# Gram products three or four banks later, x1's low half before the sum beside it, and half of the last rectifications on VectorE

## The chip, the cores and the metric

The kernel runs on one core of a Trainium2 chip. The metric is the device time in microseconds of one execution. Each kernel is executed several times, and the median counts.

## What is computed

The reference is a recommender tower. 512 samples each pick 40 rows of 16 numbers from 40 tables (`e`, 512 x 40 x 16). Three layers of a compressed interaction network follow, and a small multilayer perceptron ends it:

```python
x = e; outputs = []
for k in (k0, k1, k2):                       # 128 x 40 x 40, then 128 x 128 x 40 twice
    x = einsum('bhd,bmd,ohm->bod', x, e, k)
    outputs.append(sum(x, axis=-1))
z = concatenate(outputs, axis=1)             # 512 x 384
h = concatenate([z, dense_ctx], axis=1)      # 512 x 400
h = maximum(h @ W_top1 + b_top1, 0)          # 512 columns
h = maximum(h @ W_top2 + b_top2, 0)          # 256 columns
y = h @ W_top3
```

## The kernel before

The 512 samples are cut into 16 groups of 32. A group has 32 x 16 = 512 columns (sample, d), which are four tiles of 128. Everything around a group is written out by hand as a program for each engine, and the place of each piece is given by a bank number q from 0 to 39.

The second layer fills most of the time. For tile j (0 to 3) of group g, TensorE multiplies the tile of x1 (high and low halves, for precision) with k1 in ten banks of 512 columns, q = 10j to 10j + 9. `bank(g, q)` (L303) makes three passes (L317, L318, L319) into one of five PSUM buffers `ps_y`. A bank is read either by VectorE or by ScalarE: in even tiles ten banks alternate S V S V..., in odd tiles they go S V S S V S S V S V. VectorE (`macs`, L461) makes four multiply-adds into `sums`. ScalarE (`scale_bank`, L553) makes four scalings, of a tile's first two S banks into `sums`, and of the others into a ring `scaled`, from which GpSimd adds them to `sums` (L726). I call these adds slots: 14 in a group, three in even tiles and four in odd ones. Behind each of the first six slots GpSimd also issues the gathers (L701) for the group after next, eleven in all.

TensorE must not overwrite a buffer before its reader is done with it, which is a wait of bank q on the reader of bank q - 5:

```python
gf, qf = (g, q - YR) if q >= YR else (g - 1, q - YR + NQ)
if gf >= 0 and OWNER[qf] == "V":
    pe.wait_ge(mac_done, (gf * NV + RANK[qf] + 1) * MB)
```

When a tile is summed, VectorE reduces it (`reduce_x2`, L476, L482) at q = 10j + 6 of the tile after it, once GpSimd has made that tile's adds. Then TensorE forms the tile's Gram product with the blocks of e (`gram_block`, L321, L328) into the one buffer `ps_tail`, and ScalarE copies it out (`gram_out`, L601, L609). In ScalarE's program this copy stands two banks behind the place of the product. `GRAM[g]` is the list of the pairs (q, tile): in an ordinary group the third and fourth tile of the group before at 0 and 10, and the group's own first and second tile at 20 and 30. `ps_tail` also takes the transposed e of the next group (`x0_blocks`, L331, L341), at q = 5 (in groups 0 and 9 at q = 9), and before it writes there it waits until the last Gram product has been copied out:

```python
if grams:
    pe.wait_ge(gram_ready, grams)
```

Beside the banks runs the first layer of the next group. VectorE makes seven products at q = 15, 17, ..., 27 (`product`, L503), TensorE multiplies them at q = 20, 22, ..., 32 (`pair_matmul`, L300) into `ps_x1`, ScalarE takes the high half (`x1_high`, L599) and VectorE the low half (`x1_low`, L508). Bank 0 of the next group waits for the low half. `z0_sum` (L513) stands at q = 38.

The third layer and the perceptron run once for each half of the batch: for the first half spread over groups 8 (`TURN`) and 9, for the second half behind the last bank, in the tail. The perceptron's first layer (`mlp1_dense` to `mlp1_z2`, L354 to L369) goes there to four banks (`ps_h1`), each rectified by ScalarE (`relu1`, L628). The second layer (`mlp2`, L386) starts when all four are rectified, puts both of its outputs into `ps_z`, and ScalarE rectifies both (`relu2`, L634). `mlp3` (L393) follows, and the copy out of y (L639). Group 15's products of Gram number 62 and 63 also stand behind the last bank.

SP issues the loads in the order of the groups. It waits for `gram_full` of the last product of a group before it lays the blocks of the group after next (`lay_blocks`).

Of the kernel before, what the change touches and what calls it, by code (L numbers as in the profile page):

```python
# [6 lines left out]
P = 128  # L7
GB = 32
G = B // GB
KB = P // D  # L10
DG = GB // KB
# [10 lines left out]
YR = 5  # L22
# [13 lines left out]
HT = NT // 2  # L36
HB = B // 2
# [14 lines left out]
PROD_Q = (15, 17, 19, 21, 23, 25, 27)  # L52
PAIR_Q = tuple(q + 5 for q in PROD_Q)
FIRST_Q = 12
X1_HIGH_Q, X1_LOW_Q, Z0_Q = 34, 36, 38
REDUCE_Q = 6

TURN = HALF
X0B_Q = [9 if g in (0, TURN + 1) else 5 for g in range(G)]
GRAM = [((0, DG * g - 2), (10, DG * g - 1), (20, DG * g), (30, DG * g + 1)) for g in range(G)]  # L60
GRAM[0] = ((20, 0), (30, 1))
GRAM[TURN] = ((0, HT - 2), (10, HT - 1))
GRAM[TURN + 1] = ((1, HT), (4, HT + 1), (7, HT + 2), (12, HT + 3), (20, HT + 4), (30, HT + 5))
LAYER3_Q, LAYER3_STEPS = 13, 27
IN_SBUF = (0, TURN + 1, TURN + 2)
IN_PSUM = tuple(L for L in range(G) if L not in IN_SBUF)
# [5 lines left out]
O1, O2 = F1 // P, F2 // P  # L72
# [6 lines left out]
ALU = mybir.AluOpType  # L79
ACT = mybir.ActivationFunctionType  # L80
# [3 lines left out]
def build(nc, ids, base, table, dense_t, k0a, k0b, k1, k2, w1, w1d, b1, w2, b2, w3, ident_in, mask_in, select_in, out):  # L84
    with ExitStack() as ctx:
        def sb(name, shape, dt=F32):
            return ctx.enter_context(nc.sbuf_tensor(name, shape, dt))

        def sem(name):
            return ctx.enter_context(nc.semaphore(name))  # L90
# [7 lines left out]
        w2_sb = sb("w2_sb", [P, O1, F2])  # L98
        w3_sb = sb("w3_sb", [P, O2])
        b1_sb = sb("b1_sb", [P, O1])  # L100
        b2_sb = sb("b2_sb", [P, O2])
# [23 lines left out]
        h1_sb = sb("h1_sb", [P, O1, HB])  # L125
        h2_sb = sb("h2_sb", [P, O2, HB])
# [7 lines left out]
        ps_y, ps_x1, ps_tail, ps_z = ps[0:YR], ps[YR], ps[YR + 1], ps[YR + 2]  # L134
# [43 lines left out]
        z2_ready = sem("z2_ready")  # L178
        h1_full = sem("h1_full")
        h1_ready = sem("h1_ready")  # L180
        h2_full = sem("h2_full")
        h2_ready = sem("h2_ready")
        y_full = sem("y_full")
        y_ready = sem("y_ready")

# [1 line left out]
        x0_runs = x0_t[:].rearrange("m s (b d) -> m s b d", d=D)  # L187
        row_runs = rows_in[:].rearrange("p s (t d) -> p s t d", d=D)
        ps_h1 = (ps_x1, *ps_y[0:O1 - 1])

        block = ctx.enter_context(nc.Block())

# [88 lines left out]
        def _(pe):  # L281
# [21 lines left out]
            def bank(g, q):  # L303
                j, n = q // NB, q % NB
                if q == 0:
                    pe.wait_ge(x1l_ready, g + 1)
                if g == 0 and j == 0:
                    pe.wait_ge(k1l_ready, n + 1)
# [3 lines that stand above are left out]
                elif gf >= 0:  # L312
                    pe.wait_ge(scaled_ready, gf * NS + RANK[qf] + 1)
                y, full = ps_y[q % YR], yv_full if OWNER[q] == "V" else ys_full
                hi, lo = x1_hi[:, g % XR, j * P:(j + 1) * P], x1_lo[:, g % XR, j * P:(j + 1) * P]
                ks = slice(n * COLS, (n + 1) * COLS)
                pe.matmul(y[:], hi, k1_hi[:, ks], start=True, stop=False)  # L317
                pe.matmul(y[:], hi, k1_lo[:, ks], start=False, stop=False)  # L318
                pe.matmul(y[:], lo, k1_hi[:, ks], start=False, stop=True).then_inc(full, 1)  # L319
# [62 lines left out]
            def mlp2(h, o):  # L382
                if o == 0:
                    pe.wait_ge(h1_ready, (h + 1) * O1)
                for i in range(O1):
                    ins = pe.matmul(ps_z[:, o * HB:(o + 1) * HB], w2_sb[:, i, o * P:(o + 1) * P],  # L386
                                    h1_sb[:, i, :], start=(i == 0), stop=(i == O1 - 1))
                ins.then_inc(h2_full, 1)

            def mlp3(h):  # L390
                pe.wait_ge(h2_ready, (h + 1) * O2)
                for i in range(O2):
                    ins = pe.matmul(ps_z[0:1, 0:HB], w3_sb[:, i:i + 1], h2_sb[:, i, :],  # L393
                                    start=(i == 0), stop=(i == O2 - 1))
                ins.then_inc(y_full, 1)
# [17 lines left out]
            for g in range(G):  # L413
                x0_groups = g + 1
                for q in range(NQ):
                    bank(g, q)
                    if g == 0 and q == PICK_Q:
                        pick_x0(1, ps_z)
                    if g + 1 < G and q in PAIR_Q:
                        pair_matmul(g + 1, PAIR_Q.index(q))  # L420
                    if g + 1 < G and q == X0B_Q[g]:
                        x0_blocks(g + 1, grams)
                        x0_groups = g + 2
                    for at, n in GRAM[g]:
                        if at == q:
                            gram_block(n, x0_groups)
                            grams = n + 1
                    if g == TURN and 0 <= q - LAYER3_Q < LAYER3_STEPS:
                        if q == LAYER3_Q:
                            pe.wait_ge(late_in, 16 * 8)  # L430
                        a = q - LAYER3_Q
                        layer3(0, a * M // LAYER3_STEPS, (a + 1) * M // LAYER3_STEPS)
                    if g == TURN + 1:
                        for o in range(O1):
                            if q == MLP1_Q[o // 2][o % 2]:
                                mlp1(0, o)
                        if q in MLP2_Q:
                            mlp2(0, MLP2_Q.index(q))
                        if q == MLP3_Q:
                            mlp3(0)  # L440
            gram_block(NT - 2, G)
            for o in range(O1):
                if o == 1:
# [9 lines left out]
                mlp1_z1(1, o, ps_h1[o][:, 0:HB])  # L453
            for o in range(O1):
                mlp1_z2(1, o, ps_h1[o][:, 0:HB])
            for o in range(O2):
                mlp2(1, o)
            mlp3(1)

        @block.vector  # L460
        def _(dve):  # L461
# [14 lines left out]
            def reduce_x2(n):  # L476
                g, j = n // DG, n % DG
                dve.wait_ge(mac_done, (g * NV + V_AT[j + 1]) * MB)
                dve.wait_ge(pool_added, g * NADD + ADD_AT[j + 1])
                if n >= X2R:  # L480
                    dve.wait_ge(gram_full, n - X2R + 1)
                dve.tensor_reduce(x2_k[:, n % X2R, :], sums[:, n % NJ].rearrange("p s o -> p o s"),  # L482
                                  AX.X, ALU.add).then_inc(x2_ready, 1)
# [52 lines left out]
            for g in range(G):  # L536
                dve.wait_ge(x0g_ready, g + 1)
                for q in range(NQ):
# [8 lines left out]
                    if g + 1 < G and q == Z0_Q:  # L547
                        z0_sum(g + 1)
            reduce_x2(NT - 1)

        @block.scalar
        def _(act):
# [74 lines left out]
                    act.wait_ge(h2_full, h * O2)  # L627
                act.activation(h1_sb[:, o, :], src, ACT.Relu, bias=b1_sb[:, o:o + 1]).then_inc(h1_ready, 1)  # L628

            def relu2(h, o):  # L630
                act.wait_ge(h2_full, (h + 1) * O2)
                if h and o == 0:
                    act.wait_ge(y_full, h)
                act.activation(h2_sb[:, o, :], ps_z[:, o * HB:(o + 1) * HB], ACT.Relu,  # L634
                               bias=b2_sb[:, o:o + 1]).then_inc(h2_ready, 1)

            def y_out(h):
# [14 lines left out]
            for g in range(G):  # L652
                act.wait_ge(x0g_ready, g + 1)
                for q in range(NQ):
                    if OWNER[q] == "S":
                        scale_bank(g, q)
                    if g == 0 and q == PICK_Q + 1:
                        x0_out(1, ps_z)
                    if g + 1 < G and q == X0B_Q[g] + 2:
                        x0g_out(g + 1)  # L660
                    for at, n in GRAM[g]:
                        if at + 2 == q:
                            gram_out(n)
                    if g + 1 < G and q == X1_HIGH_Q:
                        x1_high(g + 1)
                    if g + 1 in IN_PSUM and q == FIRST_Q:
                        first_out(g + 1)
                    if g == TURN and q == LAYER3_Q:
                        z1_out(0)
                    if g == TURN and q == NQ - 1:  # L670
                        act.wait_ge(late_in, 16 * 8)
                        z2_out(0)
                    if g == TURN + 1 and q in RELU1_Q:
                        for o in (2 * RELU1_Q.index(q), 2 * RELU1_Q.index(q) + 1):
                            relu1(0, o, ps_z[:, o % 2 * HB:(o % 2 + 1) * HB], o // 2 * 2 + 1)
                    if g == TURN + 1 and q == RELU2_Q:
                        for o in range(O2):
                            relu2(0, o)
                    if g == TURN + 1 and q == Y_Q:
                        y_out(0)  # L680
            gram_out(NT - 2)
            gram_out(NT - 1)
            z1_out(1)
            z2_out(1)
            for o in range(O1):
                relu1(1, o, ps_h1[o][:, 0:HB], o)
            for o in range(O2):
                relu2(1, o)
            y_out(1)

        @block.gpsimd
# [95 lines left out]
```

## Time and profile before

| | us |
|---|---|
| median of three executions | 713.47 (713.31 to 713.76) |
| the profiled execution, whole | 713.96 |
| its span in the trace | 712.0 |
| TensorE busy | 667.6 |
| VectorE, ScalarE, GpSimd busy | 531.9, 441.0, 466.4 |

The median is of unprofiled executions. The durations below come from the profiled one: its span is 712.0 us, and 1.96 us more lie around the span. TensorE's busy time overlaps from one matmul to the next, so the distance between the starts of two passes tells more than their durations.

### The profile page before, as it was taken

How to read it: one execution, taken by the hardware profiler on the slowest of the kernel's cores; microseconds unless marked ns; L12 is line 12 of the kernel's file. 1: busy time of each engine (PE TensorE's matmuls, PEld its weight loads, DVE VectorE, ACT ScalarE, POOL GpSimd, SP SyncE). 2: the span in 40 equal slices, each digit the busy share in tenths (PEclk: the TensorE clock that was granted, in tenths of full speed). 3: DMA queues.
4: the chain of work that ended last, by engine and by line, in shares of the span. 5: the costliest groups of instructions: out<-in, count | busy, mean ns of one | idle time of the engine just before them, and what ended most of it. 6: DMA issues, size and time to landing. Idle time of an engine off the chain costs nothing.

```text
span 712.0 us, 10301 instructions
## 1 busy us (share of the span) xinstructions
PE 667.6 (94%) x2645; PEld 485.5 (68%) x2645; DVE 531.9 (75%) x1373; ACT 441.0 (62%) x1540; POOL 466.4 (66%) x406
## 2 busy tenths in 40 slices
PE   0899999999999999999999989999999999999998
PEld 0576767767676767676777766776767676767776
DVE  2567879798787878787964658878878787989910
ACT  1275857667676758586743555776767685858801
POOL 5768685868687777868582474486877777545610
PEclk9999999999999999999999999999999999999999
DMA  7232246332322222222223002223222122210000
GB/s 227 48 83 53 77 134 187 92 84 50 81 51 49 59 51 81 49 78 53 82 50 85 1 18 49 71 50 85 49 72 50 38 82 50 70 46 2 0 1 0
DMA packets 54762, 45.20 MB, mean 63 GB/s; under 512 B 35129, under 2 KB 37809, under 8 KB 54449
## 3 DMA queue, kind: packets, MB, share of 16 engines
q1 hardware_dynamic: 48659, 39.75, 20.1%
q0 software_dynamic: 5632, 1.33, 2.2%
q10 hardware_dynamic: 414, 3.48, 1.5%
q8 instruction: 21, 0.34, 0.2%
q14 instruction: 36, 0.29, 0.1%
HBM read 9.31 MB, written 0.00 MB: 13 GB/s over the span
## 4 chain that ended last, share of the span: by engine, by line
PE 38%; POOL 32%; issue 13%; DVE 11%; ACT 5%; DMA 1%; POOLq 0%; SPq 0%; ACTq 0%; DVEq 0%
POOL rows_in L701 20%; POOL sums L726 13%; PE ps_y L317 8%; PE ps_y L319 7%; PE ps_y L318 7%; DVE x_k L482 7%; PE ps_z L348 5%; PE ps_x L300 4%; PE ps_tail L328 4%; DVE sums L473 2%; ACT scaled L567 2%; ACT sums L567 2%; DVE x_lo L508 1%; PE ps_z L386 1%; DVE prod L503 1%
## 5 line engine op out<-in xcount | busy, mean ns | idle before, releaser
L726 POOL TENSOR_TENSOR sums<-sums,scaled 128x512 f32<-128x512 f32 x224 | 288.7, 1292 | 163.0 <-ACT scaled L567 151.3
L473 DVE SCALAR_TENSOR_TENSOR sums<-ps_y,x_g,sums 128x128 f32<-128x128 f32 x1152 | 318.7, 341 | 81.0 <-PE ps_y L319 74.0
L317 PE MATMUL ps_y<-k_hi,x_hi 128*128 128x512 f32 x640 | 305.2, 477 | 5.2 <-DVE x_lo L508 5.2
L567 ACT ACTIVATE scaled<-ps_y,x_g 128x128 f32<-128x128 f32 x896 | 248.1, 403 | 84.5 <-PE ps_y L319 82.6
L319 PE MATMUL ps_y<-k_hi,x_lo 128*128 128x512 f32 x640 | 252.9, 395 | 0.0
L318 PE MATMUL ps_y<-k_lo,x_hi 128*128 128x512 f32 x640 | 252.6, 395 | 0.0
L567 ACT ACTIVATE sums<-ps_y,x_g 128x128 f32<-128x128 f32 x512 | 148.0, 385 | 125.2 <-PE ps_y L319 114.1
L701 POOL DMA_INDIRECT rows_in<-table,idx x176 | 176.8, 1005 | 43.0 <-issue 30.0
L482 DVE TENSOR_REDUCE x_k<-sums 128x128 f32<-128x1024 f32 x64 | 127.3, 1989 | 44.8 <-issue 38.1
L317 PEld LDWEIGHTS ps_y<-k_hi,x_hi 128*128 128x128 f32 x640 | 120.2, 188 | 56.1 <-issue 16.9
L318 PEld LDWEIGHTS ps_y<-k_lo,x_hi 128*128 128x128 f32 x640 | 120.5, 188 | 43.0 <-issue 16.4
L319 PEld LDWEIGHTS ps_y<-k_hi,x_lo 128*128 128x128 f32 x640 | 120.3, 188 | 29.2
L300 PE MATMUL ps_x<-prod,pairs 120*128 120x512 f32 x224 | 114.3, 593 | 0.1
L503 DVE TENSOR_TENSOR prod<-second,ps_z 120x512 f32<-120x512 f32 x91 | 61.1, 672 | 0.0
L328 PE MATMUL ps_tail<-blocks,x_k 128*128 128x328 f32 x128 | 47.6, 454 | 11.3 <-DVE x_k L482 11.1
L300 PEld LDWEIGHTS ps_x<-prod,pairs 120*128 120x128 f32 x224 | 42.0, 189 | 12.3 <-DVE prod L503 2.9
L328 PEld LDWEIGHTS ps_tail<-blocks,x_k 128*128 128x128 f32 x128 | 23.4, 191 | 32.7 <-DVE x_k L482 21.1
L348 PE MATMUL ps_z<-gram,k_sb 128*128 128x256 f32 x160 | 39.2, 380 | 1.6 <-ACT gram L609 1.6
L348 PEld LDWEIGHTS ps_z<-gram,k_sb 128*128 128x128 f32 x160 | 30.1, 189 | 10.8 <-issue 6.3
L609 ACT ACTIVATE gram<-ps_tail 128x328 f32<-128x328 f32 x64 | 29.5, 461 | 6.1 <-PE ps_tail L328 6.1
L400 PE MATMUL ps_y<-k_hi 128*128 128x512 f32 x9 | 3.9, 611 | 20.6 <-ACT k_hi L645 20.6
L400 PEld LDWEIGHTS ps_y<-k_hi 128*128 128x128 f32 x9 | 2.8, 327 | 21.2 <-ACT k_hi L645 20.6
(64 smaller groups left out, 160.5 us busy)
## 6 DMA issues: line engine op xcount, KB each, us to landing
second<-x_t SPq DMA_DIRECT2D x108, 240.0 KB, 3.3
first<-x_t SPq DMA_DIRECT2D x45, 80.0 KB
rows_in<-table,idx POOLq DMA_INDIRECT x176, 2.4
gram<-k ACTq DMA_DIRECT2D x1, 2560.0 KB, 14.2
k_sb<-k SPq DMA_DIRECT2D x1, 2560.0 KB, 10.0
x_t<-x_t SPq DMA_DIRECT2D x28, 80.0 KB
blocks<-x_g SPq DMA_DIRECT2D x128, 10.0 KB
x_t<-rows_in SPq DMA_DIRECT2D x28, 27.5 KB
```

The lines of the kernel that those rows point to most:

```text
L300: pe.matmul(ps_x1[:], pairs[:, t * H:(t + 1) * H], prod[:, t % PR, :], start=(t == 0), stop=(t == NPAIR - 1)).then_inc(pair_mm, 1)
L317: pe.matmul(y[:], hi, k1_hi[:, ks], start=True, stop=False)
L318: pe.matmul(y[:], hi, k1_lo[:, ks], start=False, stop=False)
L319: pe.matmul(y[:], lo, k1_hi[:, ks], start=False, stop=True).then_inc(full, 1)
L328: pe.matmul(ps_tail[:, 0:GW], x2_k[:, n % X2R, :], blocks[:, g % 2, k, :], start=True, stop=True).then_inc(gram_full, 1)
L348: ins = pe.matmul(ps_z[:, 0:HB], k2_sb[:, m * H:(m + 1) * H], gram[:, m, :], start=(m == 0), stop=(m == M - 1))
L473: dve.scalar_tensor_tensor(out=acc, in0=y, scalar=s, in1=acc, op0=ALU.mult, op1=ALU.add).then_inc(mac_done, 1)
L482: dve.tensor_reduce(x2_k[:, n % X2R, :], sums[:, n % NJ].rearrange("p s o -> p o s"), AX.X, ALU.add).then_inc(x2_ready, 1)
L503: dve.tensor_tensor(prod[:, t % PR, :], src, ps_z[0:ROWS, :] if L in IN_PSUM else first[:], ALU.mult).then_inc(prod_ready, 1)
L567: ins = act.activation(dst[:, i * H:(i + 1) * H], ps_y[q % YR][:, i * H:(i + 1) * H], ACT.Copy, scale=x0_g[:, g % GR * DG + j, n * MB + i: ...
L701: pool.indirect_dma_start(rows_in[0:n, g % 2, t * D:(t + 1) * D], None, table, bass.IndirectOffsetOnAxis(ap=idx[0:n, c:c + 1], axis=0)).th ...
L726: pool.tensor_tensor(dst, dst, scaled[:, add % SR, :], ALU.add).then_inc(pool_added, 1)
```

## The change

The Gram products move from q = 0, 10, 20, 30 to 3, 13, 23, 34 in ordinary groups, and by two to four banks in the others where they move at all. Their copies on ScalarE move with them, since they stand two banks behind. `X1_HIGH_Q` goes from 34 to 33 and `X1_LOW_Q` from 36 to 34, by which the low half comes ahead of the reduction at q = 36 on VectorE. In the tail VectorE makes the rectifications of outputs 1 and 3 of the first layer and of output 1 of the second. The second layer goes there input by input, each waiting for its own rectification, with its outputs in two banks (`ps_h2`) of their own.

```diff
-X1_HIGH_Q, X1_LOW_Q, Z0_Q = 34, 36, 38
+X1_HIGH_Q, X1_LOW_Q, Z0_Q = 33, 34, 38
...
-GRAM = [((0, DG * g - 2), (10, DG * g - 1), (20, DG * g), (30, DG * g + 1)) for g in range(G)]
-GRAM[0] = ((20, 0), (30, 1))
-GRAM[TURN] = ((0, HT - 2), (10, HT - 1))
-GRAM[TURN + 1] = ((1, HT), (4, HT + 1), (7, HT + 2), (12, HT + 3), (20, HT + 4), (30, HT + 5))
+GRAM = [((3, DG * g - 2), (13, DG * g - 1), (23, DG * g), (34, DG * g + 1)) for g in range(G)]
+GRAM[0] = ((23, 0), (34, 1))
+GRAM[TURN] = ((3, HT - 2), (10, HT - 1))
+GRAM[TURN + 1] = ((1, HT), (4, HT + 1), (7, HT + 2), (14, HT + 3), (23, HT + 4), (34, HT + 5))
...
+        ps_h2 = (ps_y[YR - 2], ps_y[YR - 1])
...
-            for o in range(O2):
-                mlp2(1, o)
-            mlp3(1)
+            for i in range(O1):
+                if i % 2 == 0:
+                    pe.wait_ge(h1_ready, O1 + i // 2 + 1)
+                else:
+                    pe.wait_ge(h1_odd_ready, i // 2 + 1)
+                for o in range(O2):
+                    ins = pe.matmul(ps_h2[o][:, 0:HB], w2_sb[:, i, o * P:(o + 1) * P], h1_sb[:, i, :],
+                                    start=(i == 0), stop=(i == O1 - 1))
+                    if i == O1 - 1:
+                        ins.then_inc(h2_full, 1)
+            pe.wait_ge(h2_odd_ready, 1)
+            mlp3(1, O2 + 1)
...
             reduce_x2(NT - 1)
+            for o in range(1, O1, 2):
+                dve.wait_ge(h1_full, O1 + o + 1)
+                dve.wait_ge(h2_full, O2)
+                dve.tensor_scalar(h1_sb[:, o, :], ps_h1[o][:, 0:HB], b1_sb[:, o:o + 1], 0.0, ALU.add,
+                                  ALU.max).then_inc(h1_odd_ready, 1)
+            dve.wait_ge(h2_full, 2 * O2)
+            dve.wait_ge(y_full, 1)
+            dve.tensor_scalar(h2_sb[:, 1, :], ps_h2[1][:, 0:HB], b2_sb[:, 1:2], 0.0, ALU.add,
+                              ALU.max).then_inc(h2_odd_ready, 1)
...
-            for o in range(O1):
+            for o in range(0, O1, 2):
                 relu1(1, o, ps_h1[o][:, 0:HB], o)
-            for o in range(O2):
-                relu2(1, o)
+            relu2(1, 0, ps_h2[0][:, 0:HB], 0)
```

## Rows read from the trace of the kernel before

**Rows 1.** The page's first part: busy time, share of the span, instructions.

```profile
PE 667.6 (94%) x2645; PEld 485.5 (68%) x2645; DVE 531.9 (75%) x1373; ACT 441.0 (62%) x1540; POOL 466.4 (66%) x406
```

**Rows 2.** TensorE's waits: us in total, times, longest us.

```profile
PE ps_tail L328 <- DVE x_k L482: 11.1, 12, 1.3
PE ps_y L317 <- DVE x_lo L508: 5.2, 15, 1.4
```

**Rows 3.** Timeline of TensorE, banks 30 to 32 of group 4: start, us, idle before.

```profile
219.60 1.02 PE L300 MATMUL ps_x<-prod,pairs 120*128 120x512 f32 x2
221.53 0.82 PE L328 MATMUL ps_tail<-blocks,x_k 128*128 128x328 f32 x2 [0.91 <-DVE x_k L482]
...
223.12 0.40 PE L318 MATMUL ps_y<-k_lo,x_hi 128*128 128x512 f32 x1
```

**Rows 4.** Timeline of GpSimd, group 4: slot 0, then slots 6 to 9.

```profile
196.87 1.29 POOL L726 TENSOR_TENSOR sums<-sums,scaled 128x512 f32<-128x512 f32 x1 [3.11 <-ACT scaled L567]
198.34 0.99 POOL L701 DMA_INDIRECT rows_in<-table,idx  x1 [0.17 <-POOL sums L726]
...
218.16 5.39 POOL L726 TENSOR_TENSOR sums<-sums,scaled 128x512 f32<-128x512 f32 x4
```

**Rows 5.** Timeline of VectorE, second half of group 4.

```profile
219.56 1.92 DVE L482 TENSOR_REDUCE x_k<-sums 128x128 f32<-128x1024 f32 x1 [3.25 <-issue]
221.40 1.11 DVE L473 SCALAR_TENSOR_TENSOR sums<-ps_y,x_g,sums 128x128 f32<-128x128 f32 x4
...
229.04 0.69 DVE L508 TENSOR_TENSOR x_lo<-ps_x,x_hi 128x512 fp32r<-128x512 f32 x1
```

**Rows 6.** Timeline of ScalarE, group 4: copy of the Gram product, bank 4, bank 6.

```profile
195.27 0.46 ACT L609 ACTIVATE gram<-ps_tail 128x328 f32<-128x328 f32 x1
195.66 1.14 ACT L567 ACTIVATE scaled<-ps_y,x_g 128x128 f32<-128x128 f32 x4
197.62 1.14 ACT L567 ACTIVATE scaled<-ps_y,x_g 128x128 f32<-128x128 f32 x4 [0.82 <-PE ps_y L319]
```

**Rows 7.** Timeline of TensorE: bank 39 of group 4, then banks 0 to 5 of group 5.

```profile
228.89 0.39 PE L318 MATMUL ps_y<-k_lo,x_hi 128*128 128x512 f32 x1
...
230.12 0.39 PE L318 MATMUL ps_y<-k_lo,x_hi 128*128 128x512 f32 x1
...
231.38 0.39 PE L318 MATMUL ps_y<-k_lo,x_hi 128*128 128x512 f32 x1
...
233.48 0.39 PE L318 MATMUL ps_y<-k_lo,x_hi 128*128 128x512 f32 x1
...
234.74 0.44 PE L341 MATMUL ps_tail<-ident,x_t 40*128 40x40 f32 x4
```

**Rows 8.** Timeline of ScalarE at the end of group 15 and in the tail.

```profile
671.25 0.46 ACT L609 ACTIVATE gram<-ps_tail 128x328 f32<-128x328 f32 x1
671.57 4.26 ACT L567 ACTIVATE scaled<-ps_y,x_g 128x128 f32<-128x128 f32 x16
...
682.28 0.44 ACT L609 ACTIVATE gram<-ps_tail 128x328 f32<-128x328 f32 x1 [6.12 <-PE ps_tail L328]
```

**Rows 9.** Timeline of GpSimd: the last four adds.

```profile
672.82 5.54 POOL L726 TENSOR_TENSOR sums<-sums,scaled 128x512 f32<-128x512 f32 x4 [3.37 <-ACT scaled L567]
```

**Rows 10.** Stretches: busy us of PE, PEld, DVE, ACT, POOL; granted clock; DMA.

```profile
675.93:679.34 3.41, 2.85 (x13) 1.95 (x12) 1.73 (x5) 0.24 (x1) 2.29 (x2) 1.00 0.00 0
679.34:682.76 3.42, 2.91 (x7) 1.57 (x5) 1.02 (x1) 0.44 (x2) 0.00 (x0) 0.51 0.00 0
```

**Rows 11.** Timeline of the tail's end, all engines.

```profile
702.37 1.46 PE L369 MATMUL ps_y<-z_sb,w_sb 128*128 128x256 f32 x6
...
704.40 3.72 PE L386 MATMUL ps_z<-h_sb,w_sb 128*128 128x256 f32 x16 [0.57 <-ACT h_sb L628]
708.15 0.84 ACT L634 ACTIVATE h_sb<-ps_z,b_sb 128x256 f32<-128x256 f32 x2 [3.81 <-PE ps_z L386]
...
709.04 1.02 PE L393 MATMUL ps_z<-h_sb,w_sb 128*1 128x256 f32 x4 [0.93 <-ACT h_sb L634]
```

More of the change, by code:

```diff
@@ L180, in build @@
         h1_ready = sem("h1_ready")
+        h1_odd_ready = sem("h1_odd_ready")
         h2_full = sem("h2_full")
         h2_ready = sem("h2_ready")
+        h2_odd_ready = sem("h2_odd_ready")
         y_full = sem("y_full")
@@ L388, in mlp2, with mlp3 @@
                 ins.then_inc(h2_full, 1)
-            def mlp3(h):
-                pe.wait_ge(h2_ready, (h + 1) * O2)
+            def mlp3(h, relus):
+                pe.wait_ge(h2_ready, relus)
                 for i in range(O2):
@@ L439, in _ @@
                         if q == MLP3_Q:
-                            mlp3(0)
+                            mlp3(0, O2)
             gram_block(NT - 2, G)
@@ L628, in relu1, with relu2 @@
                 act.activation(h1_sb[:, o, :], src, ACT.Relu, bias=b1_sb[:, o:o + 1]).then_inc(h1_ready, 1)
-            def relu2(h, o):
-                act.wait_ge(h2_full, (h + 1) * O2)
+            def relu2(h, o, src, last):
+                act.wait_ge(h2_full, h * O2 + last + 1)
                 if h and o == 0:
                     act.wait_ge(y_full, h)
-                act.activation(h2_sb[:, o, :], ps_z[:, o * HB:(o + 1) * HB], ACT.Relu,
+                act.activation(h2_sb[:, o, :], src, ACT.Relu,
                                bias=b2_sb[:, o:o + 1]).then_inc(h2_ready, 1)
@@ L677, in _ @@
                         for o in range(O2):
-                            relu2(0, o)
+                            relu2(0, o, ps_z[:, o * HB:(o + 1) * HB], O2 - 1)
                     if g == TURN + 1 and q == Y_Q:
```

## The prediction

> **What bounds the kernel now.** I read the page's first part, the waits of TensorE, and then the timelines of all engines over one ordinary group, because these groups repeat.
>
> TensorE is busy for 94% of the span [rows 1]. It waits in two places that repeat: 11.1 us in 12 waits for the reduced tile ahead of a Gram product, and 5.2 us in 15 waits for x1's low half ahead of bank 0 [rows 2]. Read alone, that promises some 16 us. The timelines say where the time is set.
>
> The Gram product at bank 30 of group 4 waits for the reduction that starts at 219.56 and ends at 221.48 [rows 5]. That one waited for GpSimd's slot 6, the first of the four adds from 218.16, done at 219.5 [rows 4]. GpSimd has been busy without a break since slot 0 at 196.87, with adds and gathers: 22.6 us in a row. Slot 0 in turn waits for ScalarE's scaling of bank 4, which starts at 195.66 [rows 6], when that bank is complete. So an ordinary group is a loop: bank 4, its scaling, GpSimd's 22.6 us, the reduction, the rest of the group on TensorE, bank 4 of the next group. Its length: bank 4 of group 5 has its second pass at 233.48 [rows 7] and is complete 0.23 + 0.40 later, at 234.11. The same point of group 4 is at about 195.63. That is 38.48 us. What TensorE waits for is in this loop, and a wait taken away there helps only if nothing else behind the same reduction holds it.
>
> **The change part by part.** I count in second passes (L318) of a bank. Three banks take 233.48 - 231.38 = 2.10 us, 0.70 each. A Gram product between two banks costs 231.38 - 230.12 - 0.70 = 0.56 [rows 7].
>
> *Gram at 34 instead of 30.* TensorE is free after the pair product at 219.60 + 0.86 = 220.46 (the 0.86 is 228.89 - 223.12 less seven banks [rows 3, 7]), and the Gram product began at 221.53 [rows 3]: 1.07 lost. After the change TensorE runs on, through bank 31, to bank 32. This bank reuses the buffer of bank 27, which belongs to VectorE, and in VectorE's program the multiply-adds of bank 27 stand right behind the late reduction: 221.40 to 222.51 [rows 5]. From the end of a VectorE instruction to the second pass of the bank that waits for it take 0.39 us (229.04 + 0.69 to 230.12 [rows 5, 7]). So bank 32's second pass comes at 222.90 instead of 223.12 [rows 3], and the Gram product is still to be made. The wait is moved rather than removed.
>
> From there to bank 4 of the next group: before, 233.48 - 223.12 = 10.36, which holds twelve banks (8.40), one pair product (0.87), one Gram product (0.56) and the wait for the low half (0.53). After: twelve banks, one pair product, two Gram products (34 and 3), 10.39, and no wait. Bank 4 stands at 233.29, 0.19 earlier. **0.2 us for each loop that GpSimd bounds**. These are the twelve that start in groups 0 to 7 and 10 to 13, so -2.4. Both ends: nothing, if the restart after the new wait costs 0.2 more than the 0.39; 0.5, if VectorE gets to bank 27 faster.
>
> *x1's low half at 34.* The low half ends at 229.73 and bank 0 starts behind it, though bank 39's second pass is at 228.89: 230.12 - 228.89 - 0.70 = 0.53 lost [rows 5, 7]. A reduction of 1.9 stands ahead of it now. Put ahead of that, it is ready near 227.6, and the cover is 1.9 us. The reduction slips by 0.6; its Gram product is three banks later. Bank 37's multiply-adds behind it end at about 230.6, and bank 2, which needs that buffer, starts at 231.1. `X1_HIGH_Q` changes nothing: 34 is no bank of ScalarE's and no copy stands between.
>
> *The new wait: x0's blocks at q = 5.* They need `ps_tail`, so the copy of the Gram product at 3. Before, that copy (of the product at 0) ran at 195.27, ahead of the scaling of bank 4. Now it stands behind this scaling: 195.66 + 1.06 (a bank's share where sixteen scalings run in a row for 4.26 [rows 8]) = 196.72, done at 197.18. The transposes started at 234.74, in group 4's time 196.26 [rows 6, 7]; now they start at 197.2: **TensorE waits 0.94 us more** in every group but 0, 9 and 15. Behind TensorE all later banks of the group queue; behind the copy only the scaling of bank 6, ready at 197.62 before [rows 6] and 198.56 now, done at 199.7. GpSimd's slot 1 does not want it before two gathers are issued (196.87 + 1.5 + 2 x 1.3 = 200.9 [rows 4]), so the chain of the loop does not feel it. TensorE without the Gram and its wait would reach bank 32's second pass at 223.12 - 1.07 - 0.56 = 221.49; with 0.94 it is 222.43, still ahead of 222.90. The cover is 0.47; beyond that each 0.1 costs 0.1 in each group.
>
> The cover is missing where GpSimd does not bound: group 8, with the third layer between its banks (+0.94, and it had no wait for the low half to give back), and group 14, which has no gathers (+0.94 - 0.53). Group 9 keeps its wait at 9 and gives back 0.53 at its end. Together +0.8.
>
> *SP and other queues.* `lay_blocks` waits for the product that moves from 10 to 13, but in SP's order it stands behind a load that waits for a product made at q = 21. Nothing. No load, gather or transfer is added. Moving the copies 10 to 13 and 20 to 23 costs nothing as long as their tile is reduced earlier, which it is.
>
> *The end of group 15.* GpSimd's last four adds run from 672.82 to 678.36 [rows 9], the last reduction ends 2.0 later and the last Gram product hangs on it. The first of them waited for the scaling of bank 33, which began at 671.57 behind a Gram copy [rows 8]. Now this copy comes after bank 36 and bank 33 is 0.56 earlier: that slot can start about 0.87 earlier. The others follow it without a gap, 5.54 for four, but bank 35 stands where it stood and feeds the second with nothing to spare, so I take a little less: **-0.7**, the last add done at 677.6. Bounds: 0, if the copy delays bank 38's scaling; 0.9.
>
> *The rectifications.* Before, `mlp2` started at 704.40, after the fourth rectification; the passes before it started 0.21 apart from 702.37, so TensorE could take the next at 703.65 [rows 11]. Inputs 0 and 1 are rectified by then on two engines. VectorE's instruction isn't in the trace: 128 columns take 0.34 (four overlap to 1.11), 512 take 0.69 [rows 5]; I take 0.42 for 256, between these bounds. Each next input is wanted 0.85 later, so none is waited for: -0.75, and no restart, -0.15. At the end output 0 is rectified under the last passes, and one rectification of 0.42 stands where two took 0.84 [rows 11]: -0.4. **-1.3** in all, between -1.0 and -1.5.
>
> *TensorE's clock.* From 679.34 to 682.76 the granted clock was 0.51, after a stretch in which the engine was busy for 2.85 of 3.41 us, with passes of the 16-row dense product among them [rows 10]. The reduction ended at about 680.36, the last Gram product takes 0.82 at full clock [rows 3] and its copy came at 682.28 [rows 8] instead of 681.2: the half clock cost 1.05 on the path. I leave it in the sum, since the dense products stay. The Trainium skill (TensorE: Matmul & The Clock Gate, Part 1) says that activity is what releases the throttle; with one idle stretch of 0.5 us gone, by that rule the fall may not come. The trace agrees that a less busy stretch went ahead of the fall.
>
> **Sum.** -2.4 + 0.8 - 0.7 - 1.3 = -3.6 against the profiled 713.96: 710.4. The median lies 0.49 under it: **709.9**.
>
> **The rivals.**
> *A, the clock stays up in the tail.* For it: the idle stretch ahead is shorter, because bank 39's multiply-adds end earlier. Against: the thin passes stay. 709.9 - 1.05 = 708.8.
> *B, the wait at the Gram is really gone.* If bank 32 need not wait, TensorE is the bound with the copy's 0.94 in it, and each of the twelve loops gives the 0.47 of cover too: 709.9 - 5.6 = 704.3. (Without that 0.94 as well, the list of waits would promise 11.1 + 5.2 - 1.4 = 14.9.) For it: the list of waits, and slack elsewhere. Against: the order on VectorE [rows 5].
> *C, the loops give nothing.* The restart behind the new wait eats the 0.2: 709.9 + 2.4 = 712.3.
> *D, slower: the wait at q = 5 outgrows its cover.* It decides from 0.94 + 0.47 = 1.4 us on. At 2.0 us (a copy behind one more scaling) TensorE is the bound at 0.59 over 38.29, which costs 12 x 0.59 = 7.1, and 2 x 1.06 in groups 8 and 14: 709.9 + 9.2 = 719.1. Against: only one scaling stands ahead.
>
> **Chances and range.** The forecast 52%, A 21%, B 6%, C 14%, D 7%. A measurement of this kernel can hardly tell 0.2% (1.4 us) from no change, so faster means under 712.0. D is slower; of C two thirds lie within 0.2%. That makes 0.83 faster, 0.10 same, 0.07 slower. B and D hold 13%, which I leave out; the range takes in A with 0.5 a loop in place of 0.2 on half of the loops (708.8 - 1.8), and C with a little over: 707.0 to 712.7.
>
> **What would show it.** In the waits of TensorE: none left at the Gram products, none at bank 0; instead about 0.4 us at bank 32 for VectorE's multiply-adds, twelve times, and about 1 us at x0's blocks for ScalarE's Gram copy, thirteen times. Groups repeat every 38.3 us; group 14 becomes 0.4 longer. GpSimd's last add ends 0.7 earlier against bank 39. In the tail `mlp2` follows with no gap. I am wrong if bank 32 waits for nothing, if bank 4 of a group comes later than before, or if the copy at 5 holds TensorE for more than 1.4 us.

## The result and the profile after

The changed kernel takes 710.16 us (median of five, the profiled one among them, 709.99 to 710.24), against 713.48 (713.31 to 713.90) for the kernel before on the same chip: a ratio of 0.9952, 95% interval 0.9937 to 0.9966. The gain is small, but the interval excludes no change. The profiled execution took 710.12 with a span of 708.0, so 3.84 less than the profiled one before. The forecast was 709.9.

The page's first part and the waits of TensorE, to be held against [rows 1] and [rows 2]. The line numbers have moved: L331 is the Gram product, L344 the transposes of x0, L320 to L322 a bank's three passes.

```profile
PE 663.3 (94%) x2645; PEld 485.7 (69%) x2645; DVE 533.0 (75%) x1376; ACT 445.3 (63%) x1537; POOL 463.8 (65%) x406
```

```profile
PE ps_tail L344 <- ACT gram L630: 14.2, 14, 1.7
PE ps_y L320 <- DVE sums L485: 4.4, 12, 1.0
...
PE ps_y L320 <- DVE x_lo L520: 1.4, 1, 1.4
```

Of the kernel before, its list also has this row, for x0's blocks of group 9:

```profile
PE ps_tail L341 <- ACT gram L609: 1.7, 1, 1.7
```

The 11.1 us ahead of the Gram products are gone. In their place stand 4.4 us at bank 32, for VectorE's multiply-adds, and 14.2 us ahead of x0's blocks, for ScalarE's copy of a Gram product. The low half is waited for once, at the start. The waits of these kinds grew from 18.0 us (11.1 + 5.2 + 1.7) to 20.0 (14.2 + 4.4 + 1.4), and the kernel became faster: what a wait costs depends on where it lies.

TensorE in group 4, against [rows 3] and [rows 7]:

```profile
194.25 0.39 PE L321 MATMUL ps_y<-k_lo,x_hi 128*128 128x512 f32 x1
...
196.54 0.41 PE L344 MATMUL ps_tail<-ident,x_t 40*128 40x40 f32 x4 [0.96 <-ACT gram L630]
...
221.86 0.50 PE L320 MATMUL ps_y<-k_hi,x_hi 128*128 128x512 f32 x1 [0.25 <-DVE sums L485]
222.20 0.40 PE L321 MATMUL ps_y<-k_lo,x_hi 128*128 128x512 f32 x1
...
228.51 0.39 PE L321 MATMUL ps_y<-k_lo,x_hi 128*128 128x512 f32 x1
...
229.22 0.39 PE L321 MATMUL ps_y<-k_lo,x_hi 128*128 128x512 f32 x1
```

The first row is bank 4's second pass, the fourth that of bank 32, the last two those of banks 39 and 0: 0.71 apart, no wait. VectorE in the same stretch, against [rows 5]: the late reduction, the multiply-adds of bank 27 behind it, then the low half ahead of the next reduction.

```profile
218.79 1.98 DVE L494 TENSOR_REDUCE x_k<-sums 128x128 f32<-128x1024 f32 x1 [2.21 <-issue]
220.70 1.11 DVE L485 SCALAR_TENSOR_TENSOR sums<-ps_y,x_g,sums 128x128 f32<-128x128 f32 x4
...
226.17 0.68 DVE L520 TENSOR_TENSOR x_lo<-ps_x,x_hi 128x512 fp32r<-128x512 f32 x1
226.77 2.02 DVE L494 TENSOR_REDUCE x_k<-sums 128x128 f32<-128x1024 f32 x1
```

ScalarE at the start of the group, against [rows 6]: the copy now stands behind the scaling of bank 4.

```profile
194.92 1.14 ACT L588 ACTIVATE scaled<-ps_y,x_g 128x128 f32<-128x128 f32 x4 [0.81 <-PE ps_y L322]
195.93 0.46 ACT L630 ACTIVATE gram<-ps_tail 128x328 f32<-128x328 f32 x1
197.89 1.14 ACT L588 ACTIVATE scaled<-ps_y,x_g 128x128 f32<-128x128 f32 x4 [1.50 <-PE ps_y L322]
```

GpSimd, against [rows 4] and [rows 9]: slot 0, slots 6 to 9 of group 4, and the last three adds of the kernel.

```profile
196.14 1.27 POOL L746 TENSOR_TENSOR sums<-sums,scaled 128x512 f32<-128x512 f32 x1 [2.67 <-ACT scaled L588]
...
217.41 5.38 POOL L746 TENSOR_TENSOR sums<-sums,scaled 128x512 f32<-128x512 f32 x4
...
672.48 4.11 POOL L746 TENSOR_TENSOR sums<-sums,scaled 128x512 f32<-128x512 f32 x3 [0.33 <-ACT scaled L588]
```

From slot 0 to the reduction it takes 22.65 us, as before (22.69). That is the piece of the loop the change doesn't touch.

The tail, against [rows 8] and [rows 11]: the second layer's passes (L465) begin as the first layer's end, and single rectifications stand on both engines.

```profile
679.50 0.44 ACT L630 ACTIVATE gram<-ps_tail 128x328 f32<-128x328 f32 x1 [4.31 <-PE ps_tail L331]
...
699.59 1.46 PE L372 MATMUL ps_y<-z_sb,w_sb 128*128 128x256 f32 x6
...
700.22 0.48 DVE L565 TENSOR_SCALAR h_sb<-ps_y,b_sb 128x256 f32<-128x256 f32 x1 [21.63 <-PE ps_y L372]
...
700.88 3.62 PE L465 MATMUL ps_y<-h_sb,w_sb 128*128 128x256 f32 x16
...
704.11 0.47 ACT L655 ACTIVATE h_sb<-ps_y,b_sb 128x256 f32<-128x256 f32 x1 [2.98 <-PE ps_y L465]
704.54 0.48 DVE L569 TENSOR_SCALAR h_sb<-ps_y,b_sb 128x256 f32<-128x256 f32 x1 [2.97 <-PE ps_y L465]
705.08 1.02 PE L396 MATMUL ps_z<-h_sb,w_sb 128*1 128x256 f32 x4 [0.58 <-DVE h_sb L569]
```

Where the time came from, stage by stage. A stage runs between the second passes of bank 0 of two groups in the profiled executions, in us:

| stage | before | after | difference | forecast |
|---|---|---|---|---|
| start to group 0 | 37.76 | 37.66 | -0.10 | 0 |
| groups 0 to 7 | 307.94 | 306.61 | -1.33 | -1.5 |
| group 8 | 54.19 | 55.20 | +1.01 | +0.94 |
| group 9 | 53.68 | 52.69 | -0.99 | -0.53 |
| groups 10 to 13 | 154.06 | 153.39 | -0.67 | -0.8 |
| group 14 | 37.32 | 37.79 | +0.47 | +0.41 |
| group 15 to bank 39 | 29.52 | 30.07 | +0.55 | 0 |
| bank 39 to layer 3 | 8.40 | 6.68 | -1.72 | -0.7 |
| layer 3 to the end | 29.13 | 27.91 | -1.22 | -1.3 |
| sum | 712.0 | 708.0 | -4.0 | -3.5 (-3.6 with the text's rounding) |

An ordinary loop takes 38.35 in place of 38.51. Of the 1.72 before layer 3, about 1.0 is the half clock, which the profiled execution after does not have; e1 below separates the two. A stretch there with its clock, against [rows 10]:

```profile
676.68:680.09 3.41, 2.79 (x12) 1.77 (x11) 1.91 (x1) 0.56 (x2) 0.00 (x0) 1.00 0.00 0
```

### The profile page after: what moved, and what is told of

Its sections match the earlier page's. It is cut to its first block, busy times and chain, and to the rows that moved or that the text cites. A ratio compares the mean times of both kernels' runs of the same rounds, so it can differ in the third digit from the quotient of the medians.

```text
span 708.0 us, 10305 instructions
## 1 busy us (share of the span) xinstructions
PE 663.3 (94%) x2645; PEld 485.7 (69%) x2645; DVE 533.0 (75%) x1376; ACT 445.3 (63%) x1537; POOL 463.8 (65%) x406
## 3 DMA queue, kind: packets, MB, share of 16 engines
q0 software_dynamic: 5632, 1.33, 1.8%
## 4 chain that ended last, share of the span: by engine, by line
PE 46%; POOL 33%; issue 14%; DVE 3%; ACT 2%; DMA 1%; POOLq 0%; SPq 0%; DVEq 0%; ACTq 0%
POOL rows_in L721 20%; POOL sums L746 13%; PE ps_y L320 10%; PE ps_y L321 10%; PE ps_y L322 10%; PE ps_z L351 5%; PE ps_x L303 4%; PE ps_tail L331 3%; DVE sums L485 2%; ACT scaled L588 2%; DVE prod L515 1%; DMA base_sb<-base 1%; PE ps_y L465 0%; PE ps_z L389 0%; PE ps_z L362 0%
## 5 line engine op out<-in xcount | busy, mean ns | idle before, releaser
L588 ACT ACTIVATE scaled<-ps_y,x_g 128x128 f32<-128x128 f32 x896 | 253.8, 386 | 121.8 <-PE ps_y L322 121.0
L320 PE MATMUL ps_y<-k_hi,x_hi 128*128 128x512 f32 x640 | 316.2, 494 | 5.8 <-DVE sums L485 4.4
L322 PE MATMUL ps_y<-k_hi,x_lo 128*128 128x512 f32 x640 | 252.7, 395 | 0.0
L721 POOL DMA_INDIRECT rows_in<-table,idx x176 | 174.3, 990 | 43.1 <-issue 30.0
L588 ACT ACTIVATE sums<-ps_y,x_g 128x128 f32<-128x128 f32 x512 | 146.5, 370 | 81.5 <-PE ps_y L322 81.0
L320 PEld LDWEIGHTS ps_y<-k_hi,x_hi 128*128 128x128 f32 x640 | 120.2, 188 | 62.3 <-issue 20.3
L322 PEld LDWEIGHTS ps_y<-k_hi,x_lo 128*128 128x128 f32 x640 | 120.4, 188 | 29.1
L331 PE MATMUL ps_tail<-blocks,x_k 128*128 128x328 f32 x128 | 45.8, 439 | 0.0
L331 PEld LDWEIGHTS ps_tail<-blocks,x_k 128*128 128x128 f32 x128 | 23.9, 188 | 6.2 <-DVE x_k L494 0.3
L344 PE MATMUL ps_tail<-ident,x_t 40*128 40x40 f32 x64 | 6.6, 229 | 14.2 <-ACT gram L630 14.2
## 6 DMA issues: line engine op xcount, KB each, us to landing
gram<-k ACTq DMA_DIRECT2D x1, 2560.0 KB, 14.2
```

What stands on the lines that cost most here:

```text
L331: pe.matmul(ps_tail[:, 0:GW], x2_k[:, n % X2R, :], blocks[:, g % 2, k, :], start=True, stop=True).then_inc(gram_full, 1)
L588: ins = act.activation(dst[:, i * H:(i + 1) * H], ps_y[q % YR][:, i * H:(i + 1) * H], ACT.Copy, scale=x0_g[:, g % GR * DG + j, n * MB + i: ...
L721: pool.indirect_dma_start(rows_in[0:n, g % 2, t * D:(t + 1) * D], None, table, bass.IndirectOffsetOnAxis(ap=idx[0:n, c:c + 1], axis=0)).th ...
```

## The experiments

All were compared with the kernel before on their own chip (713.9 to 714.3 there); "loop" is the distance of bank 0 in ordinary groups of the profile, 38.5 before. The mean granted clock of an execution tells how many half-clock stretches it had, as one of 3.41 us takes 0.0024 off it (3.41 x 0.5 / 712): 1.000 is none, 0.998 or 0.997 one, 0.995 two, 0.993 three.

| kernel | us | before beside it | ratio, 95% | loop |
|---|---|---|---|---|
| e1, tail only | 712.72 | 713.94 | 0.9982, 0.9973 to 0.9991 | 38.5 |
| e2, Gram products only | 711.38 | 713.94 | 0.9969, 0.9957 to 0.9980 | 38.36 |
| e3, x1 only | 707.97 | 713.94 | 0.9906, 0.9892 to 0.9919 | 38.00 |
| e4, x1 and tail | 706.43 | 713.94 | 0.9890, 0.9875 to 0.9905 | 38.00 |
| e5, gathers spread | 701.70 | 714.28 | 0.9822, 0.9782 to 0.9863 | 37.31 |
| e6, changed kernel, spread | 703.91 | 714.28 | 0.9850, 0.9815 to 0.9886 | 37.80 |
| e7, x1, tail, spread | 692.42 | 714.28 | 0.9699, 0.9656 to 0.9741 | 36.78 |
| e8, late Gram products | 704.04 | 714.28 | 0.9846, 0.9808 to 0.9883 | 37.68 |
| e9, e7 with group 9 mended | 689.91 | 713.87 | 0.9659, 0.9641 to 0.9677 | 36.80 |

**One part at a time.** e1 has only the tail of the diff; e2 only the lines of `GRAM`; e3 only the line of `X1_HIGH_Q`; e4 all but the lines of `GRAM`.

```diff
 e3, and e4 beside the tail's part:
-X1_HIGH_Q, X1_LOW_Q, Z0_Q = 34, 36, 38
+X1_HIGH_Q, X1_LOW_Q, Z0_Q = 33, 34, 38
```

> The kernel before with only the tail's part: VectorE makes half of the rectifications, the second layer goes input by input. My account: the loops stay at 38.5 us, layer 3's first pass to the end of the span shrinks from 29.13 to 27.9, as in the changed kernel, and the time falls by 1.2 us to 712.3. Rival (the tail of the changed kernel is shorter because of what its earlier parts do): less than 0.5 us. The clock: if a half-clock stretch of 3.4 us ahead of layer 3 belongs to the old order at the end of group 15 (which this kernel keeps), it shows here too.

Measured: 1.22 us faster, layer 3 to the end as in the changed kernel. The tail's part is worth what it was priced at. And this profile had no half-clock stretch although its end of group 15 is the old one: bank 39 to layer 3 took 7.40 us there, against 8.40 with the stretch in the kernel before and 6.68 after. So of the 1.72 gained there 1.0 is the clock and 0.72 the change.

> The kernel before with only the Gram products moved; x1's halves stay at 34 and 36, the tail is the old one. My account: the Gram product at 34 fills the time in which bank 0 waited for x1's low half (bank 0 is free at 229.92 and allowed at 229.90 in group 4's time), so moving the low half adds nothing on top: loops of 38.3 us, and the whole change less its tail, 711.4. Rival (the early low half is what gives the gain within the change, 0.5 us a group): loops of 38.8 or more and over 716.

Measured: 711.38, 2.56 less than the kernel beside it, where I had set 2.1 less; loops of 38.36, equal to the changed kernel's 38.35. In this profile too banks 39 and 0 stand 0.70 apart, with the low half still behind the reduction. So moving the low half adds nothing once a Gram product stands at 34: the product fills the time in which bank 0 waited. Its waits:

```profile
PE ps_tail L341 <- ACT gram L609: 14.2, 14, 1.7
PE ps_y L317 <- DVE sums L473: 4.6, 12, 1.1
```

> The kernel before with only x1's halves moved to 33 and 34. My account: bank 0 waits 0.53 us for the low half within the loop that GpSimd bounds, and with the Gram products in their old places nothing fills that time: each of 12 loops and groups 9 and 14 lose 0.53, 7.4 us in all, 706.1; loops of 37.95 us. The waits ahead of the Gram product at 30 stay, and grow by nothing. Rival (a loop bound by GpSimd gives nothing on TensorE's side, as the small gain of the whole change suggests): 713 or a little under.

Measured: 5.97 us faster than before, with loops of 38.00 us, so 0.51 each, and the waits ahead of the Gram products still there:

```profile
PE ps_tail L328 <- DVE x_k L482: 11.4, 12, 1.3
PE ps_tail L341 <- ACT gram L609: 1.7, 1, 1.7
```

7.4 were expected. Ordinary groups give what was forecast (0.51 in place of 0.53); in the profile, group 9 lost 1.05 to a half-clock stretch, and its start came 1.1 later than in the profile before. By the mean clock (0.997 to 0.998) four of the five executions had such a stretch; the one without took 705.65. The rival is out: time taken between bank 32 and bank 4 does shorten a group that GpSimd bounds, as this stretch is part of the loop.

> The changed kernel with the Gram products put back to 0, 10, 20, 30. My account: the gain of the low half (7.4) and of the tail (1.2) add up: 704.9, which is 5 us faster than the whole change, since the moved Gram products only put another wait (0.96 us at bank 5) and a Gram product in the place of one. Rival (the later Gram products carry the gain): slower than 710.2.

Measured: 706.43, 7.5 less than the kernel beside it. The whole change less the moved Gram products is worth more than twice the whole change (3.3). The moved Gram products take back some 4 us, most of it in the loops: the product that moves from 30 to 34 leaves the part that GpSimd's chain covers. Bank 4 to bank 32 takes 27.95 in the changed kernel against 28.16 in e4, but bank 32 to bank 4 takes 10.37 against 9.82, one Gram product more.

**GpSimd's chain.** e5 to e7 spread the gathers:

```diff
+GATHERS = {**{s: (s,) for s in range(7)}, 7: (7, 8), 8: (9, 10)}
...
-                        for t in (2 * slot, 2 * slot + 1):
+                        for t in GATHERS.get(slot, ()):
```

> The kernel before with GpSimd's eleven gathers of a group spread: one behind each of slots 0 to 6, two behind slots 7 and 8, in place of two behind each of slots 0 to 4 and one behind slot 5. Slot 6 then ends five gathers (6.4 us) earlier. My account (an ordinary group is bound by GpSimd from slot 0 to slot 6): the wait ahead of the Gram product at 30 is gone, loops of 37.3 us, 15 us off, 698.5. Rival (VectorE or the buffers bound the group and GpSimd is only in step): loops above 38 and 711 or more.

Measured: 12.6 us faster, loops of 37.31. TensorE no longer waits for a reduced tile; of the repeating waits the low half's remains:

```profile
PE ps_y L318 <- DVE x_lo L509: 5.1, 15, 1.4
PE ps_tail L342 <- ACT gram L610: 1.7, 1, 1.7
```

The same number of gathers and adds, in another order on GpSimd, and the group is 1.2 us shorter: GpSimd's way to slot 6 was the bound. The median is 2.4 short of the expected 15. In the profile the twelve loops give 13.9, and it had two half-clock stretches, of about 1.05 us of lost time each, one in group 9 and one at the end; the other three executions had two or three each (0.995 and 0.993).

> The changed kernel with the gathers spread in the same way. Now TensorE bounds the group, so the 0.96 us wait at x0's blocks, which costs nothing in the changed kernel's twelve loops, must be paid in each: loops of 37.8 us (36.8 without it), 6.5 us off the changed kernel, 703.7, slower than the kernel before with the same spread. Rival (that wait is always hidden): loops of 36.8 and 692.

Measured: 703.91, loops of 37.80, and slower than e5 as expected. TensorE's list is this, with bank 32's wait gone:

```profile
PE ps_tail L345 <- ACT gram L631: 14.2, 14, 1.7
PE ps_z L352 <- ACT gram L631: 1.6, 2, 1.0
```

The wait at bank 5 has the same 0.96 as in the changed kernel, where it lay under GpSimd's chain in twelve groups. Here it is paid in all of them: 37.80 against 36.78 in e7.

> Gathers spread, x1's halves early, the tail's part, the Gram products in their old places. Everything that waited in an ordinary group is gone: loops of 36.8 us, which is 40 banks, seven pair products, four Gram products and the transposes; 692. Rival (bank waits appear as VectorE reaches 88% of the group): loops of 37.3 and 698.

Measured: 692.42, loops of 36.78, which leaves no repeating wait of TensorE in an ordinary group. The rival with waits for banks did not come. Its page and what TensorE waits for:

```profile
PE 659.5 (96%) x2645; PEld 486.6 (71%) x2645; DVE 531.4 (77%) x1376; ACT 441.2 (64%) x1537; POOL 466.1 (68%) x406
```

```profile
PE ps_tail L345 <- ACT gram L631: 1.7, 1, 1.7
PE ps_z L352 <- ACT gram L631: 1.6, 2, 1.0
PE ps_y L321 <- DVE x_lo L521: 1.4, 1, 1.4
```

**Gram products under GpSimd's chain.** e8 keeps the gathers and puts the products behind bank 5:

```diff
-GRAM = [((3, DG * g - 2), (13, DG * g - 1), (23, DG * g), (34, DG * g + 1)) for g in range(G)]
+GRAM = [((9, DG * g - 3), (12, DG * g - 2), (16, DG * g - 1), (24, DG * g)) for g in range(G)]
```

> The changed kernel with the Gram products where TensorE has time: the second, third and fourth tile of the group before at q = 9, 12 and 16, the group's own first tile at 24 (in groups 7 to 9 and 15 the places that the third layer needs), the gathers as they were. Between bank 32 and bank 4 of the next group no Gram product is left, and at bank 5 none is in x0's way. My account: the loop is GpSimd's 27.9 us to bank 32 and 9.3 us from there, 37.2 to 37.3; 697. Rival (the Gram products' place is indifferent to a GpSimd-bound loop): 38.3 and 710.

Measured: 704.04, loops of 37.68. The place matters, by 0.67 a loop, but I had set 1.1. From bank 4 to bank 32 it takes 28.06, and from there to bank 4 9.62 in place of 9.3: banks 2 and 4 come 0.16 and 0.23 late. I take it that their readers lack the time that a Gram product ahead of them gave; no run separates that. Group 15 takes 31.22 against 30.07 in the changed kernel, and the profile has a half-clock stretch in group 9. On the other side the product at 12 waits for the copy of the one at 9:

```profile
PE ps_tail L333 <- ACT gram L632: 3.3, 13, 0.3
```

**The best version.** e9 is e7 with two places of group 9 changed, which also takes away the longest wait inside the groups:

```diff
-X0B_Q = [9 if g in (0, TURN + 1) else 5 for g in range(G)]
+X0B_Q = [9 if g == 0 else 11 if g == TURN + 1 else 5 for g in range(G)]
...
-(7, HT + 2), (12, HT + 3)
+(7, HT + 2), (14, HT + 3)
```

> The kernel of e7 with x0's blocks of group 9 at q = 11 instead of 9 and that group's Gram product of 12 at 14. TensorE's longest wait inside the groups, 1.7 us at bank 9 for the copy of a Gram product, has its cover then, and the 0.2 us wait at 12 is gone. My account: group 9 takes 53.16 - 1.7 - 0.5 = 51.0 us, e7 less 2.2, about 690.2. A half-clock stretch has been seen right behind that wait in three of eight profiles and never elsewhere inside the groups, so none is to be seen there. Rival (the copy's order only moves the wait): group 9 within 0.3 of 53.2.

Measured: 689.91, group 9 51.28 where e7 has 53.16; a wait of 0.3 is left at bank 11. It is 20 us faster than the changed kernel. The 1.88 of group 9 is read from the two profiles; the 2.5 between the medians of e7 and e9 is not all its doing. Of e7's four executions two had the clock throughout (690.09 and 691.15), the others two and three half-clock stretches (693.68 and 694.99), while e9's four, 689.19 to 690.13, had one each. The two profiled executions took the same 690.09: e9's has a stretch at the end, and its group 2 took 37.51 where e7's took 37.07. (The expectation says three of eight; counted over all profiles, the half-clock stretch stood behind the 1.7 us wait in four of the ten that have this wait: e3, e4, e5 and e8.) In e9 none stood in the groups, and one stood behind its last bank.

## Why the prediction was right, and where it wasn't

**The loop.** Right, and the runs show it. The wait for the tile moved to bank 32 and was followed by a Gram product; a loop became 0.16 shorter where 0.19 was worked out (the sum took it as 0.2). Bank 4 to bank 32 takes 27.95 (forecast 27.91, the reduction takes 0.06 longer), bank 32 to bank 4 10.37 (10.39). e5 settles that GpSimd's way to slot 6 was the bound, not merely in step.

**The wait at bank 5.** Right in size (0.96 for 0.94, thirteen times) and in what hides it. e6 takes the cover away and pays it in every group. Rival D's mechanism is real; its size stayed 0.5 under the point from which it would decide.

**The low half.** The sum held, but the part was given to the wrong edit. The text took its 0.53 out of the stretch by the move to 34, and put the Gram product at 34 into it. e2 shows that the Gram product alone does both; e3 that the move alone, with the Gram products left, is worth 0.51 a loop. Had each edit been walked alone, the text would have found that one part of the change gives twice as much as the whole.

**Group 9.** The term was 0.47 too small. The Gram product at 12 waited for the copy of x0's blocks; the list says 0.2 us, but between the second passes of banks 12 and 13 it cost 0.47 (1.72 against 1.25), and it has gone with the move to 14. I left it out.

**Group 15.** This term was missed: +0.55. The text says that moving the copies from 10 to 13 and from 20 to 23 costs nothing, and never walks the banks behind the moved products in this group. It has no pair products and no blocks of x0 to wait for. VectorE makes the reduction at q = 6 and then the multiply-adds that free bank 12's buffer, and bank 12, which used to stand behind a Gram product, now arrives before it is done; so does bank 32. Their steps are 0.95 in place of 0.70, twice. The second passes of banks 11 and 12, after and before:

```profile
651.61 0.40 PE L321 MATMUL ps_y<-k_lo,x_hi 128*128 128x512 f32 x1
...
652.56 0.40 PE L321 MATMUL ps_y<-k_lo,x_hi 128*128 128x512 f32 x1
```

```profile
653.75 0.40 PE L318 MATMUL ps_y<-k_lo,x_hi 128*128 128x512 f32 x1
...
654.45 0.40 PE L318 MATMUL ps_y<-k_lo,x_hi 128*128 128x512 f32 x1
```

In e6 they are there as well (0.96 and 0.97), in e5 and e7, with the old places, not. No wait of TensorE is listed for it; only the distance of the passes shows it.

**The end and the tail.** The adds end 0.7 earlier against bank 39, as forecast. VectorE's rectification takes 0.48 (0.42 taken, bounds 0.34 and 0.69). Layer 3 to the end gives 1.22 for 1.3, and e1 gives 1.22 by itself.

**The clock.** The sum left the half clock in place; the profile after has none, and the 1.0 us that this gives back is there. Whether the change did it stays open. At the end of group 15 three of the seven profiles with the old order have such a stretch (before, e5 and e9; e1, e3, e4 and e7 have none), and none of the four with a Gram product at 34 there (after, e2, e6, e8), which is too few to tell. By the mean clock of each execution, none of the five of the changed kernel had a stretch anywhere, and of seventeen of the kernel before, measured beside e1, twelve had none. The Trainium skill (TensorE: Matmul & The Clock Gate, Part 1) has activity release the throttle. The traces agree in that these falls stood behind a stretch with waits, 2.85 us busy of 3.41 in the kernel before [rows 10] and 1.79 of 3.49 in e3 (below). They don't bear out my use of it: e1 keeps the old order with its idle time and had no fall, and in the changed kernel's row above a stretch with 2.79 us busy of 3.41 passed without one.

**How near the number came.** The median lies 0.26 over the forecast, nearer than the terms deserve. By the table of stages, 1.1 us came out longer than forecast (0.55 of it in group 15, 0.3 in the loops) and 1.6 shorter (1.0 the clock, 0.46 group 9). That these cancel is luck.

**The rivals.** A's picture is there, no half clock in any execution, but not its 708.8: the terms that came out longer, group 15 above all, lie on top of it. B is out: the wait at bank 32 is there, twelve times. C, by which the loops give nothing, is out: they gave 2.0 us. D did not happen.

## What to carry to other kernels

Find the loop that sets the period before pricing a wait: the same 0.96 us wait cost nothing while GpSimd's chain covered it and was paid in full once it didn't. Then price every edit alone as well as all together, since an edit that fills a gap (a product put into a wait) takes away the worth of another that closes it, and look at what else the blocking engine does ahead of the instruction that is waited for: five gathers put behind slot 6 in place of ahead of it gave nearly four times what the whole change gave. Times between the starts of passes show short waits that the list of waits does not.

## What was not expected of the hardware

The granted clock fell to half, 1.2 GHz, for 3.4 us in some executions of a kernel and not in others, with the same program. By the mean granted clock, six of e1's eleven executions had no such stretch (median 712.45) and five had one (712.86). Of seventeen of the kernel before, measured beside e1, twelve had none (713.79) and five had one (713.95). These differences are 0.4 and 0.2 us, less than the 1.06 read from two profiles below; where the stretches of executions without a profile lay is not on record. A pair of stretches from the profile of e3, in group 9, where TensorE had waited 1.7 us, shows what the engine did before it fell; the columns are those of [rows 10].

```profile
408.70:412.19 3.49, 1.79 (x10) 1.18 (x9) 1.46 (x6) 2.21 (x7) 2.97 (x4) 1.00 0.06 4
412.19:415.60 3.41, 3.41 (x10) 2.66 (x9) 1.04 (x4) 1.34 (x5) 2.92 (x3) 0.50 0.08 5
```

Group 9 took 54.22 there against 53.16 in e7, the same group without it: 1.06 us. Besides, the second pass of the first bank came between 37.5 and 38.9 us after the start in the eleven profiles. Both are as large as what the smaller edits here give, so the loops inside a profile say more of those than the medians do.
